# Tail of a three-part transformer block: small attention projections of two tiles at once in rounded halves, and its head products in pairs on separate parts of the TensorE array

## What was changed

The projections q, k and v take two tiles (256 columns) at once. Weights and normalised tokens are split in two, a half rounded to fp32r and its rest, and each fp32 product becomes three fp32r products of 256 columns. ScalarE and VectorE make the halves of the weights in the tail, and the 4 MB of weights are loaded behind the last chunk's transfers and no longer during the first stage. Scores and weighed values of two tiles are issued in turn, the first tile on partitions 0 to 31 and the second on 32 to 63 (rows of the array for scores, columns for weighed values), each into a bank of its own. The copies out of these banks are shared between ScalarE and VectorE. The output product of the context gets one bank to itself, and seven rotate. The order on TensorE is new: the fourth tile's context products lie between the first pair's head products, and the second pair's head products lie between the first pair's gate and up products; the norms of the second pair are turned ahead of the first `down`, and `down` waits for its hidden slices one by one.

```diff
         def bank(item):
-            i = TAIL.index(item) % 8
-            return ps_s[:, i, :] if i < 4 else ps_t[:, i - 4, :] if i < 6 else ps_o[:, i - 6, :]
-        def of_head(item, a):
-            return bank(item)[a * DK:(a + 1) * DK, :].rearrange("p (h g s) -> p h g s", h=4, s=8)
-        def by_head(dst, a):
-            return dst[0:DK].rearrange("p g (h a s) -> p h a g s", a=4, s=8)[:, :, a]
+            i = TAIL.index(item) % BANKS
+            return ps_s[:, i, :] if i < 4 else ps_t[:, i - 4, :] if i < 6 else ps_o[:, 0, :]
+        def mixed_of(t, j, a):
+            u = t % 2
+            return bank(("o", t, j))[u * DK:(u + 1) * DK, :]\
+                .rearrange("p (g h a s) -> p g h a s", g=4, h=4, a=4)[:, :, :, a, :]
+        def mixed_to(t, j, a):
+            dst = mixT[a * DK:(a + 1) * DK, 4 * (t % 2):4 * (t % 2) + 4, j * 32:(j + 1) * 32]
+            return dst.rearrange("p h (g s) -> p g h s", g=4)
+        def of_head(item, a, u):
+            return bank(item)[a * DK:(a + 1) * DK, :].rearrange("p (h u g s) -> p h u g s", h=2, u=TPH, s=8)[:, :, u]
+        def by_head(dst, n, a, u):
+            return dst[u * DK:(u + 1) * DK].rearrange("p g (h a s) -> p h a g s", a=4, s=8)[:, 2 * n:2 * n + 2, a]
...
-                if n >= NCHUNK // B and n % NSTEP == 0:
-                    h = n // NSTEP - H
-                    sp.dma_start(wmix[:, bass.ts(h, D)], w_mix[:, bass.ts(h, D)]).then_inc(wmix_in, 16)
                 turn_exponents(n)
+            for m in range(4):
+                cols = slice(m * DC * D, (m + 1) * DC * D)
+                sp.dma_start(wmix[:, cols], w_mix[:, cols]).then_inc(wmix_in, 16)
...
+            def heads(name, p, n, dst):
+                act.wait_ge(full, FULL[name, p, n])
+                for u in range(TPH):
+                    for a in range(4):
+                        last = nc.scalar.copy(by_head(dst, n, a, u), of_head((name, p, n), a, u))
                 last.then_inc(act_free, 1)
+            def half_values(p, n):
+                act.wait_ge(full, FULL["v", p, n])
+                for u in range(TPH):
+                    for a in range(2):
+                        last = nc.scalar.copy(by_head(vT, n, a, u), of_head(("v", p, n), a, u))
+                last.then_inc(vh_ok, 1)
+            def split_mix(m):
+                act.wait_ge(wmix_in, 16 * 4)
+                cols = slice(m * DC * D, (m + 1) * DC * D)
+                nc.scalar.copy(wmix_hi[:, cols], wmix[:, cols]).then_inc(wmixh_ok, 1)
...
+            for m in range(3):
+                split_mix(m)
+            ctx_columns(2)
             normalise(("x", 1))
+            norm_columns(("x", 0))
+            norm_columns(("x", 1))
+            heads("q", 0, 0, qT)
+            heads("q", 0, 1, qT)
+            normalise(("x", 2))
+            ctx_columns(3)
+            half_values(0, 0)
+            half_values(0, 1)
             values(0)
+            values(1)
             for j in range(4):
                 mixed(0, j)
+            norm_columns(("x", 2))
             normalise(("x", 3))
+            norm_columns(("x", 3))
+            heads("q", 1, 0, qT)
+            heads("q", 1, 1, qT)
             normalise(("f", 0))
             normalise(("f", 1))
+            for j in range(EARLY_GU):
+                shift_gu(j)
+            half_values(1, 0)
+            half_values(1, 1)
+            norm_columns(("f", 0))
+            norm_columns(("f", 1))
+            for item in LATE:
+                if item[0] == "gu":
+                    j = item[2]
+                    silu_gate(0, j)
+                    if j:
+                        round_hidden(0, j - 1)
+                    if j + EARLY_GU < HC:
+                        shift_gu(j + EARLY_GU)
+                    else:
+                        shift_down(j + EARLY_GU - HC)
+                elif item[0] == "vt":
+                    values(item[1])
+                elif item[0] == "o" and item[1] == 2:
+                    mixed(2, item[2])
...
+            def half_values(p, n):
+                dve.wait_ge(full, FULL["v", p, n])
+                for u in range(TPH):
+                    for a in range(2, 4):
+                        if u == TPH - 1 and a == 3:
+                            dve.wait_ge(vh_ok, 2 * p + n + 1)
+                        last = nc.vector.tensor_copy(by_head(vT, n, a, u), of_head(("v", p, n), a, u))
+                last.then_inc(dve_free, 1)
+            def mixed(t, j):
+                dve.wait_ge(full, FULL["o", t, j])
                 for a in range(4):
-                    last = nc.vector.tensor_copy(by_head(kT, a), of_head(("k", t), a))
+                    last = nc.vector.tensor_copy(mixed_to(t, j, a), mixed_of(t, j, a))
                 last.then_inc(dve_free, 1)
+            def mix_low(m):
+                dve.wait_ge(wmixh_ok, m + 1)
+                cols = slice(m * DC * D, (m + 1) * DC * D)
+                nc.vector.tensor_tensor(wmix_lo[:, cols], wmix[:, cols], wmix_hi[:, cols].bitcast(F32),
+                                        ALU.subtract).then_inc(wmixl_ok, 1)
...
+            def norm_low(norm):
+                t = norm[1]
+                dve.wait_ge(nh_ok, NORM_TURNS.index(norm) + 1)
+                nc.vector.tensor_tensor(nT_lo[:, :, t % 2, :], bank(norm).rearrange("p (c s) -> p c s", c=DC),
+                                        nT_hi[:, :, t % 2, :].bitcast(F32), ALU.subtract).then_inc(dve_free, 1)
...
+            def context_head(t, h):
+                if h == 0:
+                    if t:
+                        pe.wait_ge(out_free, t)
+                    else:
+                        pe.wait_ge(o_used, NQT)
+                if h % 4 == 0:
+                    pe.wait_ge(act_free, FREE["ctx", t, h // 4])
+                last = nc.tensor.matmul(ps_o[:, 1, :], ctxT[:, h, :], wo_abs[:, h * D:(h + 1) * D],
+                                        start=(h == 0), stop=(h == H - 1))
+                if h == H - 1:
+                    last.then_inc(out_full, 1)
...
-            def mix_in(t):
-                pe.wait_ge(act_free, FREE["x", t])
-                pe.wait_ge(wmix_in, 16 * H)
-                for m, name in enumerate(("q", "k", "v")):
-                    o = empty((name, t))
-                    for g in range(4):
-                        for c in range(DC):
-                            w = (m * DC + c) * D + g * P
-                            last = nc.tensor.matmul(o[:, g * P:(g + 1) * P], wmix[:, w:w + P], ynT[:, t % 2, c, :],
-                                                    start=(c == 0), stop=(c == DC - 1))
-                    last.then_inc(full, 1)
-            def mix_values(t):
-                pe.wait_ge(act_free, FREE["v", t])
-                o = empty(("vt", t))
+            def mix_in(p, names):
+                pe.wait_ge(dve_free, FREE["x", 2 * p + 1])
+                for name in names:
+                    m = "qkv".index(name)
+                    pe.wait_ge(wmixl_ok, m + 1)
+                    for n in range(2):
+                        o = empty((name, p, n))
+                        for i in range(2):
+                            for c in range(DC):
+                                w = (m * DC + c) * D + (2 * n + i) * P
+                                cols = o[:, i * S:(i + 1) * S]
+                                hi = nT_hi[:, c, :, :].rearrange("p u s -> p (u s)")
+                                lo = nT_lo[:, c, :, :].rearrange("p u s -> p (u s)")
+                                nc.tensor.matmul(cols, wmix_hi[:, w:w + P], hi, start=(c == 0), stop=False)
+                                nc.tensor.matmul(cols, wmix_hi[:, w:w + P], lo, start=False, stop=False)
+                                last = nc.tensor.matmul(cols, wmix_lo[:, w:w + P], hi, start=False,
+                                                        stop=(c == DC - 1))
+                        last.then_inc(full, 1)
...
+            def mix_scores(p, j):
                 if j == 0:
+                    pe.wait_ge(act_free, FREE["q", p, 1])
+                    pe.wait_ge(dve_free, FREE["k", p, 1])
+                o = [empty(("s", 2 * p + u, j)) for u in range(TPH)]
                 for i in range(4):
+                    for u in range(TPH):
+                        rows = slice(u * DK, (u + 1) * DK)
+                        last = nc.tensor.matmul(o[u][:, i * P:(i + 1) * P], kT[rows, 4 * j + i, :],
+                                                qT[rows, 4 * j + i, :], start=True, stop=True)
+                        if i == 3:
+                            last.then_inc(full, 1)
+            def mix_weighed(p, j):
                 if j == 0:
+                    pe.wait_ge(act_free, FREE["vt", 2 * p + 1])
+                pe.wait_ge(dve_free, FREE["s", 2 * p + 1, j])
+                o = [empty(("o", 2 * p + u, j)) for u in range(TPH)]
                 for i in range(4):
+                    for u in range(TPH):
```

(215 more changed lines are left out.)

160 lines of the change are left out of this document (44 added, 116 removed).

## What the kernel has to compute

```python
x = x + xattn(layernorm(x), ctx_512, ...)   # 16 heads, 4096 keys of width 128 per batch, absorbed weights
x = x + attn(layernorm(x), Wq, Wk, Wv, Wo)
x = x + ffn(layernorm(x), ...)

def attn(x):                                # 16 heads of 32; heads of one token attend to each other
    q, k, v = (x @ Wq), (x @ Wk), (x @ Wv)  # each (b, n, 16, 32)
    scores = einsum('bnhd,bnkd->bnhk', q, k)
    return einsum('bnhk,bnkd->bnhd', scores, v).reshape(b, n, d) @ Wo

def ffn(x):                                 # hidden 1408, integer weights less 128, times a scale per row
    return qlinear(silu(qlinear(x, wq_gate, s_gate)) * qlinear(x, wq_up, s_up), wq_down, s_down)
```

## Where the time went without the edit

| | before |
|---|---|
| median of 3 runs | 1190.52 us (1183.87 to 1191.18) |
| time of the profiled execution | 1180.03 us |
| its span, mean granted TensorE clock | 1178.2 us, 0.991 |
| TensorE busy, over the span | 1101.9 us (94%) |
| VectorE busy | 869.2 us (74%) |
| ScalarE busy | 721.0 us (61%) |
| GpSimd busy | 495.7 us (42%) |

### One profiled run, no edit

The page is one execution under the profiler, slowest core; times in us unless marked ns, Lnnn a source line. Parts: engine busy times, 40 slices in busy tenths (PEclk is TensorE's granted clock), DMA queues, the critical chain, the costliest instruction groups (busy, mean ns, idle before and its releaser), DMA issues.

```text
span 1178.2 us, 24034 instructions
## 1 busy us (share of the span) xinstructions
PE 1101.9 (94%) x9610; PEld 859.8 (73%) x9610; DVE 869.2 (74%) x914; ACT 721.0 (61%) x1114; POOL 495.7 (42%) x684
## 2 busy tenths in 40 slices
PE   4889988999999999997999999999999899999988
PEld 3444436888888888886788888888788656777877
DVE  3999876989999998997888988888888511122433
ACT  1223226878787887886777777877777523424722
POOL 2983361666676454553355444554444200000000
PEclk9999989999999999999999999999999999999999
DMA  8443305999999999997999999999999820050000
GB/s 327 134 142 102 116 27 94 185 187 186 189 189 182 191 185 190 185 187 132 206 191 198 191 194 201 189 200 193 198 190 185 159 108 1 1 197 1 1 19 18
DMA packets 553742, 175.90 MB, mean 149 GB/s; under 512 B 534816, under 2 KB 540960, under 8 KB 553504
## 3 DMA queue, kind: packets, MB, share of 16 engines
q1 hardware_dynamic: 552016, 169.14, 77.4%
q10 hardware_dynamic: 1616, 5.24, 1.2%
HBM read 39.07 MB, written 1.05 MB: 34 GB/s over the span
## 4 chain that ended last, share of the span: by engine, by line
PE 40%; DMA 10%; ACT 1%; DVE 1%; issue 1%; SPq 0%; DVEq 0%
DMA pt_both<-p_both 10%; PE ps_o L1194 4%; PE ps_o L1195 4%; PE ps_o L1198 4%; PE ps_s L1166 3%; PE ps_s L1244 2%; PE ps_t L1244 2%; PE ps_s L1168 2%; PE ps_s L1167 2%; PE ps_s L1261 2%; PE ps_t L1166 1%; PE ps_o L1261 1%; PE ps_t L1168 1%; PE ps_t L1167 1%; PE ps_t L1261 1%; PE ps_s L1339 1%
## 5 line engine op out<-in xcount | busy, mean ns | idle before, releaser
L880 DVE SCALAR_TENSOR_TENSOR p_both<-prob,p_both 128x1024 f16<-128x1024 f32 x256 | 327.8, 1281 | 63.9 <-ACT p_both L613 59.9
L613 ACT ACTIVATE p_both<-prob 128x1024 f16<-128x1024 f32 x256 | 270.7, 1057 | 112.3 <-DMA pt_both<-p_both 97.7
L1194 PE MATMUL ps_o<-kn_hi,pt_both 128*128 128x128 f16 x2048 | 258.5, 220 | 18.7 <-DMA pt_both<-p_both 18.3
L1194 PEld LDWEIGHTS ps_o<-kn_hi,pt_both 128*128 128x128 f16 x2048 | 194.0, 98 | 91.3 <-issue 64.4
L1195 PE MATMUL ps_o<-kn_lo,pt_both 128*128 128x128 f16 x2048 | 256.1, 219 | 0.0
L622 ACT ACTIVATE prob<-ps_s,nmax 128x1024 f32<-128x1024 f32 x172 | 191.0, 1110 | 37.0 <-DVE nmax L888 35.0
L888 DVE TENSOR_REDUCE nmax<-ps_s 128x1 f32<-128x1024 f32 x172 | 208.8, 1214 | 5.2 <-PE ps_s L1168 5.2
L1195 PEld LDWEIGHTS ps_o<-kn_lo,pt_both 128*128 128x128 f16 x2048 | 201.0, 98 | 0.0
L1198 PE MATMUL ps_o<-kn_hi,pt_both 128*128 128x128 f16 x2048 | 156.1, 219 | 0.0
L1166 PE MATMUL ps_s<-kt_hi,q_hi 128*128 128x512 f32 x344 | 150.4, 437 | 4.7 <-DVE kt_lo L902 2.8
L1168 PE MATMUL ps_s<-kt_hi,q_lo 128*128 128x512 f32 x344 | 136.6, 397 | 0.0
(11 more groups left out here) (201 smaller groups left out, 1887.8 us busy)
## 6 DMA issues: line engine op xcount, KB each, us to landing
wgu_raw<-w_gu_dram SPq DMA_DIRECT2D x11, 512.0 KB, 7.7
wq_s<-wq_t_dram SPq DMA_DIRECT2D x16, 256.0 KB, 3.6
wot_s<-wo_t_dram SPq DMA_DIRECT2D x16, 256.0 KB, 2.8
kvr<-ctx_kv_dram ACTq DMA_DIRECT2D x4, 1024.0 KB, 12.8
pt_both<-p_both SPq DMA_TRANSPOSE x256, 4.9
kvr<-w_mix_dram SPq DMA_DIRECT2D x16, 256.0 KB, 3.6
wkcq_s<-w_kcq_dram SPq DMA_DIRECT2D x16, 192.0 KB, 2.5
wdn_raw<-w_dn_dram SPq DMA_DIRECT2D x1, 2816.0 KB, 9.1
```

Of the source, the lines that this page charges most:

```text
L613: nc.scalar.mul(p_hi(n), prob[:, n % 2, :], PSCALE).then_inc(hi_done, 1)
L880: nc.vector.scalar_tensor_tensor(out=p_lo(n), in0=prob[:, n % 2, :], scalar=PSCALE, in1=p_hi(n), op0=ALU.mult, op1=ALU.subtract).then_inc( ...
L1194: nc.tensor.matmul(o, pt_hi[:, k, :], kn_hi[b][:, keys], start=(k == 0), stop=False)
```

## On the chip

The edit saved 3.9% of the run time.

| | before | after |
|---|---|---|
| median | 1187.96 us (4 runs, 1183.87 to 1191.18) | 1143.09 us (4 runs, 1135.94 to 1144.05) |
| ratio, 95% interval | | 0.9613 [0.9569, 0.9657] |
| span of the profiled execution | 1178.2 us | 1142.2 us |
| first weighed sum to first context product | 743.9 us (195.1 to 939.0) | 735.4 us (196.9 to 932.3) |
| first context product to the end | 239.2 us | 209.9 us |

In the two traces the tail gives 29.3 us and the first stage 8.5; how these 38 us stand to the 45 is told behind the experiments.

The account below looks back on a forecast made before the run. TensorE was taken to bound the tail. Projections 10, head products 12, gaps 4 and first stage 3 summed to 29 us off 1190.5, giving 1161.5 us; predicted 1161 us, 8 times in 10 between 1144 and 1177 us.

Parts of the forecast that it names:

- projections: Tail: 384 fp32 records at 44.6 us become 288 fp32r products of 256 columns at 34.6 us, removing 10 us.
- head products: Tail, scores and weighed values, 35 us together: two tiles at once save up to 17.5 us, nothing if serialised; 12 us taken.
- gaps of the tail: TensorE stands 3.4 us around the first down product, 4.0 us in two waits for the last hidden slice; net 4 us less.
- weight loads out of the first stage: 4 MB leave the first stage's transfer queues; TensorE waits only 18.7 us for turned probabilities, over both halves; 3 us counted.
- The new joints that were named: New short waits where third and fourth tiles' norms are turned and second pair's copies precede its scores; within the net 4 us.

## Afterwards

### Why the direction was right and the size was not

The kernel went from 1188 to 1143 us because its tail lost 29.3 us, 23.8 us of it work of TensorE (the tail took 239.2 us before and 209.9 after, with TensorE busy 222.0 and 198.2), and because the first stage lost its weight loads, which had cost it about 9 to 11 us. The forecast summed four terms to 29 us; two were about right and two too small.

| term | forecast | measured |
|---|---|---|
| projections, three fp32r products of 256 columns for two fp32 products of 128 | 10 us | 9.2 us by the trace, with plain fp32 put back |
| head products of two tiles in turn | 12 us | 16.6 us by the chain, and 2 us for the turned values; 9.5 us by the trace with half the overlap undone |
| gaps of the tail | 4 us | 5.5 us (TensorE idle 17.2 us before, 11.7 after) |
| weight loads out of the first stage | 3 us | 9 us by the traces, 10.7 and 15.4 us by the medians of two pairs of kernels |

**How the medians are to be read.** Single runs of one kernel differ, and so does their mean granted clock: beside one another, the kernel before ran from 1181.93 us at 0.993 to 1197.5 at 0.976, the changed one from 1138.46 at 0.991 to 1147.64 at 0.984. An estimate from a line through the runs of each kernel, with one slope for all (about 1 us for 0.001 of clock), gives at a clock of 0.987: 1186.8 us before, 1144.6 changed. With the loads alone moved the kernel before comes to 11 us less; with an edit undone the changed kernel comes to 11 us more for the loads, 8 for the loads on another queue, 9.5 for the order of the head products and 9 for plain fp32 projections, each good to some 2 us. So some 42 of the 45 us stand at equal clock, and some 3 go with the lower clock of the runs of the kernel before; whether that clock is a doing of the kernel's own waits was not tested.

**The loads are the step that failed.** The forecast said that TensorE waits only 18.7 us for turned probabilities in all, over both halves of the stage, and counted 3 us to the loads. With the loads alone moved, the kernel before took 1174.2 us in place of 1189.6 (ratio 0.988); with them alone put back, the changed kernel took 1154.7 us in place of 1144.05. Two things were missed. The waits were not spread evenly: 13.9 of them stood behind 560 us, where the loads begin, and 4.4 before, and without the loads the 13.9 fell to between 6.3 and 7.7. And they aren't the whole price: the stage itself, from its first weighed sum to the first context product, was 743.9 and 744.3 us with loads and 732 to 735 without, some 10 us, of which 8.6 to 8.8 lie behind 560 us. There ScalarE, whose waits the forecast did not price, waited 56 to 60 us for turned probabilities with the loads and 30 to 32 without; how much of that reached TensorE beyond its own waits is not shown.

What the loads collide with: not mainly the queue. Issued from another queue, they still left the kernel at 0.9724 of before, against 0.9609 without them in the stage, and ScalarE waited 51.1 us; the stage was 3.6 us shorter than with the loads in the queue of the turned probabilities, so that queue accounts for some 3 of the 11 us. The transfer engines are busy all through that stage (a share of 1.13 with the loads or without), and 4 MB there delay the turned probabilities from whichever queue they come. That fits these runs; that the bandwidth itself is the limit was not isolated.

**The head products** were given 12 us, between none and a full 17.5; this term too was sized too small. They got the full overlap: eight products of two tiles take 1.09 us where four took 1.08, so a tile pair's scores and weighed values take 2.09 us in place of 4.16, eight times. Products of the two tiles start together, a score of either at 1003.74 us and a weighed value of either at 1013.93. The Trainium skill, "TensorE: Matmul & The Clock Gate", Part 3, states that small products on separate tiles of the array, by rows or by columns, run concurrently, at some 4 ns of issue for each further one; the trace agrees on both kinds, with starts 0 to 10 ns apart. The order of issue brings half of it: with one tile's products issued after the other's, on the same array parts, the kernel took 11.6 us more, and neighbours still overlapped where the tiles changed (3.10 us for the pair of groups, between 2.09 and 4.16).

**The projections** came out as forecast: the pace was read from the gate and up products, which have the same shape, and held at 0.12 us.

**The gaps** closed by about the forecast sum, but not where it looked, so that is in part luck. It counted 3.4 us around the first `down` product and 4.0 us in two waits for the last hidden slice; one of these two, 1.98 us, lies inside the 3.4, and was counted twice. Both waits for a slice went, but in the place of the first TensorE now stands 3.2 us for the norms that were moved ahead of that product. Much of the gain came elsewhere: ahead of the projections four waits for turned norms, 4.8 us, gave way to one of 2.3. The new joints that were named, at the norms of the third and fourth tile and at the second pair's scores, cost 0.2 us; the first projections and the first gate and up product, with 2.3 and 1.5 us, were not named.

The terms of the tail add up to some 33 us, and the traces have 29.3 from the first context product to the end. About 4 us are given back. Some 1.7 us of it (an estimate from a granted clock of 0.92 over 20.7 us) is a fall of the clock behind the 2.3 us wait, told of below. Changing between kinds of products costs too: four context products between head products take 1.91 us, where twelve in a row take 5.35; the rest was not broken down. In the forecast's sum the 10 stands, 4 becomes 5.5, 12 becomes some 18 and 3 becomes 9 to 11; less the 4 given back, that is about 40 us, near the 42 at equal clock.

### What to carry to other kernels

Small products that use 32 rows or columns of the array cost half here when two independent ones are put on different parts and issued in turn; price the overlap as full, and check that the copies keep up. A load in a stage whose transfer engines are busy isn't free because its own queue has room: read the waits of the stretch in which the loads run, not of the whole stage, and those of every engine that the transfers hold, and move them to a stretch in which the engines are idle. Price a product by the pace of a group of its very shape in the trace. Moving work ahead of a product that waits can put a new wait in its place. Compare medians at the same mean granted clock.

### What the runs showed of the hardware

The granted clock may fall after quite a short stop, and does not in every execution. At the first gate and up product TensorE waited 1.5 us in two profiled executions of the changed kernel. In the first the clock stayed at 1.00 after it; in the second it fell to 0.50, the level of 1.2 GHz, for some 10 us, and the tail took 215.8 us in place of 209.9. Three more profiled executions have the same wait, with the loads put back, with the loads on another queue and with plain fp32 projections, and the clock fell to 0.50 behind it in all three. Busy time by stretch, the first execution and then the second:

```profile
1053.00:1055.00 2.00, 0.46 (x6) 0.33 (x3) 1.83 (x4) 1.98 (x3) 0.00 (x0) 1.00 0.00 0
1055.00:1057.00 2.00, 2.00 (x24) 1.86 (x22) 0.81 (x2) 0.20 (x2) 0.00 (x0) 1.00 0.04 8
1057.00:1059.00 2.00, 2.00 (x49) 1.88 (x46) 0.48 (x1) 2.00 (x4) 0.00 (x0) 1.00 0.00 0
```

```profile
1048.00:1050.00 2.00, 0.46 (x9) 0.27 (x5) 1.84 (x4) 1.98 (x3) 0.00 (x0) 1.00 0.00 0
1050.00:1052.00 2.00, 2.00 (x14) 2.00 (x15) 1.06 (x2) 0.34 (x1) 0.00 (x0) 0.78 0.04 8
1052.00:1054.00 2.00, 2.00 (x29) 1.77 (x29) 0.48 (x1) 1.20 (x2) 0.00 (x0) 0.50 0.00 0
...
1060.00:1062.00 2.00, 2.00 (x21) 1.52 (x22) 0.12 (x1) 1.77 (x4) 0.00 (x0) 0.66 0.00 0
```

Behind the wait, TensorE ran 49 records in 2 us at the full clock and at most 29 at the half, of a mix that is not quite the same.

The 2.3 us wait ahead of the first projections was followed by such a fall in the first execution, too, with 11 records in 2 us where 19 follow at the full clock:

```profile
980.00:982.00 2.00, 1.61 (x9) 1.61 (x10) 0.33 (x1) 0.00 (x0) 0.14 (x1) 0.75 0.00 0
982.00:984.00 2.00, 2.00 (x11) 2.00 (x11) 0.00 (x0) 0.00 (x0) 0.00 (x0) 0.50 0.00 0
984.00:986.00 2.00, 2.00 (x17) 2.00 (x17) 0.00 (x0) 0.91 (x3) 0.00 (x0) 0.90 0.00 0
986.00:988.00 2.00, 2.00 (x19) 2.00 (x18) 0.00 (x0) 1.94 (x6) 0.00 (x0) 1.00 0.00 0
```

Of the six profiled executions with this wait three had a granted clock of 0.86 over the 12 us behind it, and three had 1.00. Some of the scatter between executions of one kernel comes from such falls, so differences of 5 us between two traces of the tail are no evidence by themselves; the stage ahead of it agreed within 3 us.
